# A four-layer graph network on one core: source numbers as 16-bit in PSUM, every fifth (seventh) edge tile by product, another order on TensorE

## The chip, the core and the metric

The kernel runs on one core of a Trainium2 chip. Its time is the device time of one execution in microseconds (us); three runs of the kernel before gave 4476.77, 4477.39 and 4479.55, a median of 4477.39 us.

The engines are TensorE (PE in the profile; PEld is its weight load), VectorE (DVE), ScalarE (ACT), GpSimd (POOL) and SyncE (SP). SBUF is the memory that all of them read, PSUM the one that TensorE writes its products to.

## The reference

A graph of 3125 nodes with 64 features and 103125 edges, sorted by target node (dst). Four layers follow each other, each with a residual and a layer norm. Layer 0 is graph attention. Layers 1 and 3 are propagations with the matrix of edge counts. Layer 2 is the one that this change touches; cut to what matters:

```python
for l in range(3):
    m = relu(concat([x[src], edge_attr]) @ msg_W[l] + msg_b[l])      # per edge
    aggr = segment_sum(m, dst) * inv_cnt                             # per node
    x = l2norm(relu(concat([aggr, x]) @ agg_W[l] + agg_b[l]))
    if l < 2:
        edge_attr = relu(concat([x[src], x[dst], edge_attr]) @ edge_W[l] + edge_b[l])
```

Per edge, the row of its source node must be fetched from a table; per node, the messages of its edges are summed.

## The kernel before

`edge_phase` (L1242) runs three times, as edge stages A, B and C (the tags at the ends of the names: e_rows0A, ps_mB). The edges are cut into T = 202 tiles of 512, four edges to each of 128 partitions (J = 4). A node-side product has been done ahead (`project_phase`), so a table row in DRAM already holds the source's part of the message, and in B and C that of the edge update as well.

Each engine walks over the tiles with `pipeline` (L45). It takes a list of (lag, step): in turn t the engine does each step for tile t - lag, in the order of the list. The turns are grouped in rounds of R: the first two rounds and the last tiles are written out, the others are a loop of R turns. R is also the number of buffers of most tiles (`ring`), and a step's `q` is its tile's place in the round. In A, R is 7, and the loop ends at round 25 (`stop`), after which the rest is written out; in B and C, R is 8. `halves` turns lags counted in half turns into whole ones and puts the even ones first. Order between engines is by semaphores: a step waits for a count of tiles.

**The steps of a tile in A.** SP loads 512 edges' features (`load`). ScalarE copies the tile's source numbers as an index (`take_index`, L1533). GpSimd gathers the table's rows with four indirect DMAs, 128 rows each (`gather`, L1410); it waits for the index and until the message R tiles back has been formed (`msg_pre`), whose buffer it fills. TensorE turns the edge features (`turn`, L1613); ScalarE evacuates them (`evacuate`, L1552); TensorE multiplies them with the weights (`messages`, L1652); VectorE adds the gathered rows (`add_message`, L1495); ScalarE applies relu (L1573); TensorE sums by target over a window of 20 nodes (`scatter`, L1664), and VectorE adds that to an accumulator (`add`, L1503) and makes the next one-hot matrix (`build`, L496). SP stores the edge features for B (`keep_features`).

**Tiles by product.** The last tile of each round is not gathered. Its source numbers are spread over all partitions by TensorE into PSUM (`spread_sources`, L1669), VectorE compares them with the node numbers of each of the 25 blocks of 128 nodes (`compare`, L1450, in B and C `compare_mixed`, L1472), which gives one-hot matrices in bf16, and TensorE multiplies each with the node rows, held as three bf16 parts (`pick`, L1691, `pick_mixed`, L1713): 25 x 4 products. VectorE sums the three parts (`collect`, L1457; `collect_mixed`, L1481). The blocks are dealt over the turns of a round: over all R in A (`cuts`: 3 or 4 each), over the first five (BUSY) in B and C. In B and C the result is turned, evacuated (`evacuate_picked`, L1540) and multiplied by the weights within `update` and `messages`.

**Counts in A.** Beside this, A turns the matrix of edge counts, which layer 3 needs: 25 x 25 blocks, up to four per turn until tile 175. ScalarE widens them (`widen_counts`, L1581), TensorE turns them (`turn_counts`, L1730), ScalarE narrows them (`keep_counts`, L1589), SP stores them; B loads them back in 25 parts (`load_counts`).

**More steps in B and C (L = 1).** The edge features are updated: TensorE `update` (L1628, L1629), VectorE `add_sources` (L1437), ScalarE relu (L1557), TensorE `turn_new` (L1643), ScalarE `evacuate_new` (L1568).

**The order on TensorE in A** is turn (lag 1), messages (1), scatter (2), turn_counts (3), pick (1), sources (0); ScalarE works one round position behind with `lead` = 2.

Of the kernel before, what the change touches and what calls it, by code (L numbers as in the profile page):

```python
# [4 lines left out]
F32, BF16, F16, I32 = mybir.dt.float32, mybir.dt.bfloat16, mybir.dt.float16, mybir.dt.int32  # L5
# [18 lines left out]
class Shapes:  # L24


    def __init__(self, n, e):
# [8 lines left out]
        self.NW = -(-n // W)  # L36
        assert self.T == self.TF + 1 and self.TR > 0 and self.T <= 512 and W >= H
# [7 lines left out]
def pipeline(eng, n, stages, ring=4, windows=None, stop=None):  # L45

# [19 lines left out]
    last = stop or (n - 1) // ring  # L66
    for t in range(2 * ring):
        turn(t // ring, t % ring)
    with eng.Fori(2, last) as i:
        for q0 in range(ring):  # L70
            turn(i, q0)
# [72 lines left out]
def setup_phase(nc, S, G, x, src, dst, copies):  # L144
# [7 lines left out]
    with ExitStack() as ctx:  # L152
# [18 lines left out]
        with nc.Block() as block:  # L171
# [20 lines left out]
            def _(pool):  # L192
# [6 lines left out]
                pool.iota(G.node_number[:, :], [[P, S.NB]], base=0, channel_multiplier=1, allow_small_or_imprecise_dtypes=True).then_inc(iotas, 1)  # L199
# [18 lines left out]
            def _(dve):  # L218
# [4 lines left out]
                dve.memset(G.src_f[:, S.T:, :], 0.0).then_inc(x_clear, 1)  # L223
# [1018 lines left out]
def edge_phase(nc, S, G, tag, table, target_table, w_edge, w_msg, edges, known=None, keep=None, counts=None, reload=None, parts=None, mixed=None):  # L1242
# [13 lines left out]
    with ExitStack() as ctx:  # L1256
# [3 lines left out]
        R = 7 if counts else 8 if mixed else 6  # L1260
# [27 lines left out]
        if parts is not None:  # L1288
# [3 lines left out]
            ps_src, ps_g = pb("ps_src"), [pb(f"ps_g{k}") for k in (0, 1)]  # L1292
            src_now = sb("e_src_now", [P, J], F32)
# [3 lines left out]
        if mixed:  # L1297
            mixed_parts, w_spread, w_bias = mixed
            LAST, BUSY = TURNS - 1, 5
# [3 lines left out]
            ps_src, ps_g = pb("ps_src"), [pb(f"ps_g{k}") for k in (0, 1)]  # L1303
            src_now = sb("e_src_now", [P, J], F32)
# [49 lines left out]
        with nc.Block() as block:  # L1354
            @block.sync
            def _(sp):
# [24 lines left out]
                def load_counts(t, q, i):  # L1381

                    if q == 0 and not (isinstance(i, int) and i >= CHUNKS):
                        n = S.NB * S.NP // CHUNKS
# [604 lines left out]
```

## Time and profile before

| | us |
|---|---|
| median of three runs | 4477.39 |
| profiled execution | 4476.62 |
| its span, first to last instruction | 4474.9 |
| TensorE busy | 3659.0 (82%) |
| VectorE busy | 3346.2 (75%) |
| GpSimd busy | 2824.9 (63%) |
| ScalarE busy | 1730.9 (39%) |

Busy time is that of one execution. Shares are of the whole span, a mean over stages with different limits; issuing and waiting are not counted as busy. Edge stages A, B and C take some 2700 us of the span; attention, the two propagations, norms and node updates take the rest.

### The profile page before, as it was taken

To read this page: it belongs to the slowest core of one execution; us is meant where nothing else is said; L and a number is where in the kernel's file an instruction comes from. 1 tells how busy PE (TensorE), PEld (TensorE's weight loads), DVE (VectorE), ACT (ScalarE), POOL (GpSimd) and SP (SyncE) were. 2 spreads that over 40 slices of the span, in tenths; PEclk is the share of its full clock that TensorE was granted. 3 is DMA by queue.
4 is the path that set the end of the run, shared out by engine and by line. 5 is a ranking of instruction groups with operands and counts; after the bars stand their busy time and mean duration, and the time that the engine had idled before them with its cause. 6 is when DMAs were issued, how large, how long until landed. Compare 5 with 4: busy or idle time off the path is not lost. (4 is left out here: it accounts for less than half of the span.)

```text
span 4474.9 us, 117290 instructions
## 1 busy us (share of the span) xinstructions
PE 3659.0 (82%) x33211; PEld 3218.9 (72%) x33211; DVE 3346.2 (75%) x9922; ACT 1730.9 (39%) x5922; POOL 2824.9 (63%) x2950
## 2 busy tenths in 40 slices
PE   2888888888596777777778888889878888888877
PEld 1677777777495666666657888888868888888777
DVE  5788888888755777777757777778757777877665
ACT  0555555555222444444423333333333333333320
POOL 0777777777102777777746777777737777777600
PEclk9899999999697999999978999999969999999979
DMA  1222222222001333333325444444433333333200
GB/s 28 36 35 34 35 34 34 34 34 33 13 2 33 99 99 100 100 97 100 100 68 134 126 127 125 128 126 126 124 94 88 85 85 86 87 85 85 67 1 9
DMA packets 397531, 328.62 MB, mean 73 GB/s; under 512 B 189041, under 2 KB 347048, under 8 KB 397370
## 3 DMA queue, kind: packets, MB, share of 16 engines
q0 software_dynamic: 93440, 143.92, 15.1%
q1 hardware_dynamic: 301322, 182.28, 14.3%
q8 instruction: 77, 1.26, 0.1%
q10 hardware_dynamic: 2608, 0.46, 0.1%
q14 instruction: 84, 0.69, 0.1%
HBM read 251.63 MB, written 74.75 MB: 73 GB/s over the span
## 5 line engine op out<-in xcount | busy, mean ns | idle before, releaser
L586 POOL DMA_INDIRECT s_rows<-table,s_index x808 | 780.3, 966 | 246.9 <-issue 220.9
L1087 PE MATMUL ps_p<-parts,adj 128*128 128x192 bf16 (+1 forms) x3750 | 335.3, 250 | 65.5 <-DVE parts L1165 62.8
L1087 PEld LDWEIGHTS ps_p<-parts,adj 128*128 128x128 fp8e4 x3750 | 322.2, 118 | 78.6 <-issue 41.0
L707 ACT ACTIVATE s_away<-iota_p,src_neg 128x128 f16<-128x128 f16 x808 | 255.3, 386 | 0.0
L769 PE MATMUL ps_counts<-s_ohkey,s_ohsrc 128*128 128x500 f16 x808 | 217.1, 393 | 41.5 <-issue 41.0
L615 DVE TENSOR_SCALAR s_ohkey<-iota_key,s_key 128x500 f16<-128x500 f16 x808 | 242.8, 361 | 0.0
L751 PE MATMUL ps_turned<-iota_key,iota_p 128*128 128x256 f16 x1212 | 179.4, 288 | 38.2 <-PEq L134 38.2
L636 DVE TENSOR_TENSOR adj<-adj,ps_counts 128x500 f32 x202 | 134.2, 664 | 52.1 <-issue 51.1
L751 PEld LDWEIGHTS ps_turned<-iota_key,iota_p 128*128 128x128 f16 x1212 | 125.0, 103 | 55.6 <-issue 38.3
L727 ACT ACTIVATE s_mdiag<-stack_id,s_mcol 80x20 f32<-80x20 f32 x202 | 62.5, 310 | 207.8 <-DVE s_mcol L642 207.8
L1410 POOL DMA_INDIRECT e_rows0C<-table_c,e_index0C x104 | 99.6, 958 | 67.4 <-ACT e_index3C L1533 36.0
L769 PEld LDWEIGHTS ps_counts<-s_ohkey,s_ohsrc 128*128 128x128 f16 x808 | 73.1, 107 | 95.4 <-issue 53.2
L1410 POOL DMA_INDIRECT e_rows0B<-src_table,e_index0B x104 | 99.4, 956 | 65.8 <-ACT e_index3B L1533 34.4
L810 PEld LDWEIGHTS ps_sums<-s_oh,s_msg 128*69 128x69 f32 x1616 | 135.9, 151 | 1.5 <-DVE acc L682 0.6
L1410 POOL DMA_INDIRECT e_rows0A<-src_table,e_index0A x116 | 109.5, 944 | 43.4 <-issue 32.9
L642 DVE TENSOR_REDUCE s_mcol<-ps_masked 80x1 f32<-80x512 f32 x202 | 136.0, 673 | 0.6 <-PE ps_masked L787 0.4
L810 PE MATMUL ps_sums<-s_oh,s_msg 128*69 128x20 f32 x1616 | 133.7, 219 | 0.5 <-DVE acc L682 0.5
L712 ACT ACTIVATE s_ohsrc<-s_away 128x512 f16<-128x512 f16 x202 | 127.2, 630 | 17.0
L1410 POOL DMA_INDIRECT e_rows4A<-src_table,e_index4A x116 | 109.6, 945 | 37.5 <-issue 36.0
L1410 POOL DMA_INDIRECT e_rows3A<-src_table,e_index3A x116 | 109.9, 947 | 35.4 <-issue 30.2
L1410 POOL DMA_INDIRECT e_rows5A<-src_table,e_index5A x116 | 109.8, 946 | 35.4 <-issue 33.8
L1410 POOL DMA_INDIRECT e_rows2A<-src_table,e_index2A x116 | 109.5, 944 | 35.5 <-issue 33.7
(999 smaller groups left out, 13525.2 us busy)
## 6 DMA issues: line engine op xcount, KB each, us to landing
s_rows<-table,s_index POOLq DMA_INDIRECT x808
adj<-turned_counts SPq DMA_DIRECT2D x25, 400.0 KB
s_ea<-in_edge_attr_dram SPq DMA_DIRECT2D x201, 32.0 KB
e_ea0A<-in_edge_attr_dram SPq DMA_DIRECT2D x29, 128.0 KB
e_ea1A<-in_edge_attr_dram SPq DMA_DIRECT2D x29, 128.0 KB
e_ea2A<-in_edge_attr_dram SPq DMA_DIRECT2D x29, 128.0 KB
e_ea3A<-in_edge_attr_dram SPq DMA_DIRECT2D x29, 128.0 KB
e_ea4A<-in_edge_attr_dram SPq DMA_DIRECT2D x29, 128.0 KB
```

The lines of the kernel that those rows point to most:

```text
L586: pool.indirect_dma_start(rows[q][:, j, :], None, table0, bass.IndirectOffsetOnAxis(ap=index[q][:, j:j + 1], axis=0)).then_inc(rows_in[q], 16)
L615: ins = dve.tensor_scalar(ohkey[q][j][:, :], G.iota_key[:, :], key[:, bass.ds(t, 1), j], None, ALU.is_equal)
L636: dve.tensor_tensor(window, window, ps_a[:, 0:S.NB * W], ALU.add).then_inc(adj_ok, 1)
L642: dve.reduce_max(mcol[q][:, :], ps_m[0:H * W, :], axis=AX.X).then_inc(mcol_ok, 1)
L707: ins = act.activation(away[q][:, j, :], G.iota_p[:, :], ACT.Abs, bias=G.src_neg[:, bass.ds(t, 1), j])
L712: act.activation(ohsrc[q][:, :, :], away[q][:, :, :], ACT.Relu, bias=1.0, scale=-1.0).then_inc(src_ok, 1)
L727: act.activation(mdiag[q][:, :], G.stack_id[0:H * W, :], ACT.Identity, scale=mcol[q][:, 0:1]).then_inc(mdiag_ok, 1)
L751: pe.matmul(out, G.iota_p[:, :], G.iota_key[:, 0:columns], start=True, stop=True)
L769: ins = pe.matmul(ps_a[:, 0:S.NB * W], ohsrc[q][:, j, :], ohkey[q][j][:, :], start=(j == 0), stop=(j == J - 1))
L810: ins = pe.matmul(ps_w[0:C0 + 1, 0:W], msg[q][:, j, :], oh[q][:, j, :], start=(j == 0), stop=(j == J - 1))
L1087: ins = pe.matmul(ps[n % NPS][:, 0:n_cols], weights[:, b, m * P:(m + 1) * P], parts[(k - 1) % 2][:, b, 0:n_cols], start=(b == 0), stop=(b ...
L1410: pool.indirect_dma_start(rows[q][:, j, :], None, table, bass.IndirectOffsetOnAxis(ap=index[q][:, j:j + 1], axis=0)).then_inc(rows_in[q], 16)
```

## The change

- The source numbers of a product tile are held as 16-bit floats, shifted by half the number of nodes (1600), so that they stay exact: a new tile src_h, made once in setup, and the node numbers they are compared with are shifted alike. `spread_sources` writes them by a 16-bit transpose (identity ident_h, also made in setup) into a 16-bit PSUM tile, and the compare reads that.
- R is 5 in A and 7 in B and C. So tiles 4, 9, 14, ... go by product in A (40 tiles), and 6, 13, ... in B and C (28 each). The rings get as short.
- In A TensorE's order is turn (lag 1), pick (1), scatter (2), messages (1), turn_counts (3), sources (0). ScalarE's `lead` in A is 3. In B and C ScalarE's `evacuate_picked` goes from the front of the turn behind relu_message.
- Counts in A: five blocks per turn until tile 125, with a PSUM tile of two banks; B loads them back in 28 parts.
- `pipeline` writes out as many rounds ahead of the loop as the longest lag asks for, and after `stop` it has a second loop without the counts.

```diff
-        R = 7 if counts else 8 if mixed else 6
+        R = 5 if counts else 7 if mixed else 6
...
-            ps_src, ps_g = pb("ps_src"), [pb(f"ps_g{k}") for k in (0, 1)]
-            src_now = sb("e_src_now", [P, J], F32)
+            ps_src = ctx.enter_context(nc.psum_tensor("ps_src" + tag, [P, 1024], F16))
+            ps_g = [pb(f"ps_g{k}") for k in (0, 1)]
+            src_now = sb("e_src_now", [P, J], F16)
...
-            LAST, BUSY = TURNS - 1, 5
+            LAST, BUSY = TURNS - 1, min(TURNS - 2, 5)
...
-            assert 4 * R >= S.NB and S.NB * R + 6 <= S.T
-            wide = three(lambda q: sb(f"e_wide{q}", [P, 4, P], BF16))
-            turned_u8 = ring(lambda q: sb(f"e_turned{q}", [P, 4 * P], mybir.dt.uint8))
-            ps_c = pb("ps_c")
+            PERC = -(-S.NB // R)
+            assert S.NB * R + 6 <= S.T
+            wide = three(lambda q: sb(f"e_wide{q}", [P, PERC, P], BF16))
+            turned_u8 = ring(lambda q: sb(f"e_turned{q}", [P, PERC * P], mybir.dt.uint8))
+            ps_c = ctx.enter_context(nc.psum_tensor("ps_c" + tag, [P, -(-PERC // 4) * 512], F32))
...
-            group = lambda q: (4 * q, min(4 * q + 4, S.NB))
-            unturned = lambda t: not (isinstance(t, int) and t >= S.NB * R)
+            group = lambda q: (S.NB * q // R, S.NB * (q + 1) // R)
+            unturned = lambda t: not (S.late or isinstance(t, int) and t >= S.NB * R)
...
-            assert S.NB * S.NP % CHUNKS == 0
+            CHUNK = -(-S.NB * S.NP // CHUNKS)
...
-                        ins = dve.tensor_scalar(hot[b][:, :, :].rearrange("p j e -> p (j e)"), ps_src[:, :], G.node_number[:, b:b + 1], None, ALU.is_equal)
+                        ins = dve.tensor_scalar(hot[b][:, :, :].rearrange("p j e -> p (j e)"), ps_src[:, 0:CH], G.node_number[:, b:b + 1], None, ALU.is_equal)
...
-                        act.copy(src_now[:, :], G.src_f[:, LAST, :]).then_inc(src_taken, 1)
+                        act.copy(src_now[:, :], G.src_h[:, LAST, :]).then_inc(src_taken, 1)
...
-                lead = 2
+                lead = 3 if counts else 2
...
-                pipeline(act, S.T, ([(2, evacuate_picked)] if mixed else []) + [(0, take_index)] + halves(stages + [(message_at, relu_message)], lead) +
-                         ([(4, widen_counts), (6, keep_counts)] if counts else []), TURNS, stop=stop)
+                pipeline(act, S.T, [(0, take_index)] + halves(stages + [(message_at, relu_message)], lead) +
+                         ([(2, evacuate_picked)] if mixed else []) + ([(4, widen_counts), (6, keep_counts)] if counts else []), TURNS, stop=stop, S=S)
...
-                        ins = pe.matmul(ps_src[:, j * P:(j + 1) * P], src_now[:, j:j + 1].broadcast_to([P, P]), G.ident[:, :], start=True, stop=True)
+                        ins = pe.transpose(ps_src[:, j * P:(j + 1) * P], src_now[:, j:j + 1].broadcast_to([P, P]), G.ident_h[:, :])
...
-                pipeline(pe, S.T, halves(stages + [(messages_at, messages), (scatter_at, scatter)]) + ([(3, turn_counts)] if counts else []) +
-                         ([(1, pick), (0, sources)] if parts is not None else []) +
-                         ([(1, pick_mixed), (0, sources_mixed), (0, turn_picked)] if mixed else []), TURNS, stop=stop)
+                ordered = halves(stages + [(messages_at, messages), (scatter_at, scatter)])
+                if parts is not None:
+                    ordered = [(turn_at // 2, turn), (1, pick), (scatter_at // 2, scatter), (messages_at // 2, messages)]
+                pipeline(pe, S.T, ordered + ([(3, turn_counts)] if counts else []) + ([(0, sources)] if parts is not None else []) +
+                         ([(1, pick_mixed), (0, sources_mixed), (0, turn_picked)] if mixed else []), TURNS, stop=stop, S=S)
...
+                link(dve.tensor_scalar(G.src_h[:, 0:S.T, :], src_f[:, :, :], -float(S.half), None, ALU.add))
                 dve.wait_ge(ident_ok, 1)
                 link(dve.tensor_copy(G.ident_bf[:, :], G.ident[:, :]))
+                link(dve.tensor_copy(G.ident_h[:, :], G.ident[:, :]))
```

## Rows read from the trace of the kernel before

**Rows 1.** Busy times by stretch: edge stages A, B and C.

```profile
core 0: us, PE busy (x) PEld busy (x) DVE busy (x) ACT busy (x) POOL busy (x), PEclk, DMA share, GB/s
1425.00:2305.00 880.00, 649.52 (x6468) 557.14 (x6467) 635.42 (x1359) 399.16 (x978) 657.74 (x696) 0.96 0.38 98
2365.00:3266.00 901.00, 799.16 (x7541) 744.62 (x7542) 694.44 (x1676) 290.04 (x1051) 683.87 (x708) 0.95 0.45 126
3334.00:4237.00 903.00, 800.98 (x7570) 745.81 (x7569) 694.65 (x1679) 290.26 (x1050) 686.37 (x708) 0.95 0.32 86
```

**Rows 2.** Groups by line, A's gathers: busy us, mean ns, idle before.

```profile
L1410 POOL DMA_INDIRECT e_rows5A<-src_table,e_index5A x116 | 109.8, 946 | 35.4 <-issue 33.8 <-ACT e_index1A L1533 0.9 <-DVE e_msg0A L1495 0.3
```

**Rows 3.** Order of time, GpSimd: first and last gather of A, B (start, us).

```profile
1425.31 0.99 POOL L1410 DMA_INDIRECT e_rows0A<-src_table,e_index0A  x1 [0.84 <-ACT e_index3A L1533]
...
2303.71 0.94 POOL L1410 DMA_INDIRECT e_rows5A<-src_table,e_index5A  x1 [0.30 <-issue]
...
2365.93 0.95 POOL L1410 DMA_INDIRECT e_rows0B<-src_table,e_index0B  x1 [34.40 <-ACT e_index3B L1533]
...
3264.38 0.94 POOL L1410 DMA_INDIRECT e_rows1B<-src_table,e_index1B  x1 [0.30 <-issue]
```

**Rows 4.** Waits, 2450 to 3200 us: total us, times, longest.

```profile
DVE e_new_2B L1437 <- DMA e_rows6B<-src_table,e_index6B: 43.9, 16, 4.3
...
DVE e_new_1B L1437 <- DMA e_rows5B<-src_table,e_index5B: 15.4, 10, 2.0
```

**Rows 5.** Order of time, TensorE, in one round of A.

```profile
1910.95 0.52 PE L1691 MATMUL ps_g0A<-node_partsA,e_hot14A 128*128 128x192 bf16 x2
...
1917.82 1.08 PE L1669 MATMUL ps_srcA<-ident,e_src_nowA 128*128 128x128 f32 x8
...
1924.94 0.71 PE L1652 MATMUL ps_mA<-weights,e_featT_0A 128*128 128x128 f32 x4 [1.43 <-DVE e_msg3A L1495]
1925.57 0.64 PE L1664 MATMUL ps_wA<-e_oh6A,e_msg3A 128*64 128x20 f32 x8
...
1926.38 0.33 PE L1691 MATMUL ps_g0A<-node_partsA,e_hot0A 128*128 128x192 bf16 x2
...
1927.70 0.27 PE L1613 MATMUL ps_tA<-ident,e_ea1A 128*128 128x128 f32 x1
...
1928.65 0.71 PE L1652 MATMUL ps_mA<-weights,e_featT_1A 128*128 128x128 f32 x4 [0.56 <-ACT e_featT_1A L1552]
...
1930.46 0.23 PE L1730 MATMUL ps_cA<-ident_bf,e_wide3A 128*128 128x128 bf16 x1 [0.53 <-ACT e_turned5A L1589]
```

**Rows 6.** Order of time, VectorE, in the same round of A.

```profile
1923.32 0.56 DVE L1457 TENSOR_REDUCE e_rows6A<-ps_g0A 128x128 f32<-128x384 f32 x1 [1.65 <-PE ps_g1A L1691]
...
1924.38 0.42 DVE L1495 TENSOR_TENSOR e_msg3A<-ps_mA,e_rows6A 128x256 f32<-128x256 f32 x1
...
1924.96 0.74 DVE L1450 TENSOR_SCALAR e_hot4A<-ps_srcA,node_number 128x512 bf16<-128x512 f32 x1
1925.62 0.73 DVE L1450 TENSOR_SCALAR e_hot5A<-ps_srcA,node_number 128x512 bf16<-128x512 f32 x1
```

**Rows 7.** Costliest groups on the page, of the attention stage.

```profile
L586 POOL DMA_INDIRECT s_rows<-table,s_index x808 | 780.3, 966 | 246.9 <-issue 220.9
...
L615 DVE TENSOR_SCALAR s_ohkey<-iota_key,s_key 128x500 f16<-128x500 f16 x808 | 242.8, 361 | 0.0
...
L636 DVE TENSOR_TENSOR adj<-adj,ps_counts 128x500 f32 x202 | 134.2, 664 | 52.1 <-issue 51.1
```

**Rows 8.** Order of time, VectorE and TensorE, in one round of B.

```profile
2815.80 0.40 DVE L1437 TENSOR_TENSOR e_new_2B<-ps_u0B,e_rows2B 128x256 f32<-128x256 f32 x1
...
2820.32 0.40 DVE L1437 TENSOR_TENSOR e_new_3B<-ps_u0B,e_rows3B 128x256 f32<-128x256 f32 x1
...
2816.46 0.46 PE L1628 MATMUL ps_u0B<-e_winbd_3B,e_ohT3B 80*128 80x128 f32 x2 [0.40 <-DVE e_new_2B L1437]
```

**Rows 9.** Order of time, VectorE, in setup.

```profile
51.44 0.58 DVE L284 TENSOR_SCALAR src_neg<-src_r 128x808 f32<-128x808 f32 x1
```

**Rows 10.** Order of time, GpSimd, in the round of B.

```profile
2816.72 1.12 POOL L1410 DMA_INDIRECT e_rows4B<-src_table,e_index4B  x1 [0.30 <-issue]
```

More of the change, by code:

```diff
@@ L36, in __init__ @@
         self.NW = -(-n // W)
+        self.late = False
+        self.half = self.NP // 2
+        assert self.half <= 2048
         assert self.T == self.TF + 1 and self.TR > 0 and self.T <= 512 and W >= H
@@ L42, in later, with pipeline @@
     return not (isinstance(t, int) and t < ring)
-def pipeline(eng, n, stages, ring=4, windows=None, stop=None):
+def pipeline(eng, n, stages, ring=4, windows=None, stop=None, S=None):
+    lead = 1 + -(-max(lag for lag, _ in stages) // ring)
+    lead = max(lead, 2)
     def turn(i, q0):
@@ L64, in turn, with rounds @@
                 step(ring * i + (q0 - lag), q, i + borrow)
-    last = stop or (n - 1) // ring
-    for t in range(2 * ring):
-        turn(t // ring, t % ring)
-    with eng.Fori(2, last) as i:
-        for q0 in range(ring):
-            turn(i, q0)
+    def rounds(first, last):
+        with eng.Fori(first, last) as i:
+            for q0 in range(ring):
+                turn(i, q0)
+    last = (n - 1) // ring
+    for t in range(lead * ring):
+        turn(t // ring, t % ring)
+    if stop:
+        rounds(lead, stop)
+        for t in range(ring * stop, ring * min(stop + lead, last)):
+            turn(t // ring, t % ring)
+        if stop + lead < last:
+            S.late = True
+            rounds(stop + lead, last)
+            S.late = False
+    else:
+        rounds(lead, last)
     for t in range(ring * last, n + max(lag for lag, _ in stages)):
@@ L1302, in edge_phase @@
             hot = [sb(f"e_hot{b}", [P, J, P], BF16) for b in range(2 * PER)]
-            ps_src, ps_g = pb("ps_src"), [pb(f"ps_g{k}") for k in (0, 1)]
-            src_now = sb("e_src_now", [P, J], F32)
+            ps_src = ctx.enter_context(nc.psum_tensor("ps_src" + tag, [P, 1024], F16))
+            ps_g = [pb(f"ps_g{k}") for k in (0, 1)]
+            src_now = sb("e_src_now", [P, J], F16)
             picked_x, picked_xT = idle[:, 0:C].rearrange("p (j c) -> p j c", j=J), idle[:, C:2 * C]
@@ L1383, in load_counts @@
                     if q == 0 and not (isinstance(i, int) and i >= CHUNKS):
-                        n = S.NB * S.NP // CHUNKS
-                        sp.dma_start(reload[1][:, bass.ds(i * n, n)], reload[0][:, bass.ds(i * n, n)]).then_inc(reloaded, 16)
+                        n = S.NB * S.NP - CHUNK * i if isinstance(i, int) and i == CHUNKS - 1 else CHUNK
+                        sp.dma_start(reload[1][:, bass.ds(i * CHUNK, n)], reload[0][:, bass.ds(i * CHUNK, n)]).then_inc(reloaded, 16)
                 pipeline(sp, S.T, [(0, load)] + ([(R - 1 if L else 4, keep_features)] if keep is not None else []) +
-                         ([(6, store_counts)] if counts else []) + ([(R, load_counts)] if reload else []), TURNS, stop=stop)
+                         ([(6, store_counts)] if counts else []) + ([(R, load_counts)] if reload else []), TURNS, stop=stop, S=S)
                 if reload:
@@ L1411, in gather @@
                             ap=index[q][:, j:j + 1], axis=0)).then_inc(rows_in[q], 16)
-                pipeline(pool, S.T, [(0, gather)], TURNS, stop=stop)
+                pipeline(pool, S.T, [(0, gather)], TURNS, stop=stop, S=S)
             @block.vector
@@ L1506, in _ @@
                          halves([(sources_at[k], add_sources(k)) for k in range(L)] + [(message_at, add_message), (1, build), (add_at, add)]) +
-                         ([(0, compare)] if parts is not None else []) + ([(0, compare_mixed), (0, collect_mixed)] if mixed else []), TURNS, windows, stop)
+                         ([(0, compare)] if parts is not None else []) + ([(0, compare_mixed), (0, collect_mixed)] if mixed else []), TURNS, windows, stop, S)
                 dve.wait_ge(added, S.T)
@@ L1526, in take_index @@
                             act.sem_inc(indexing, 1)
-                            act.copy(src_now[:, :], G.src_f[:, bass.ds(t + R, 1), :].rearrange("p o j -> p (o j)")).then_inc(src_taken, 1)
+                            act.copy(src_now[:, :], G.src_h[:, bass.ds(t + R, 1), :].rearrange("p o j -> p (o j)")).then_inc(src_taken, 1)
                         return
@@ L1836, in gnn_program @@
         G.ident, G.ident_bf = sb("ident", [P, P], F32), sb("ident_bf", [P, P], BF16)
+        G.ident_h = sb("ident_h", [P, P], F16)
         G.blockmask = sb("blockmask", [P, J, 1], F32)
```

11 lines of the change are left out of this document (6 added, 5 removed).

## The prediction

> **What bounds the kernel now.** I read, in this order, the busy times by stage, the groups of the gathers, the order of time on GpSimd, the order of time on TensorE and VectorE inside one round, and the waits. The change touches three stages, edge stages A, B and C, which take 880, 901 and 903 us of the span [rows 1]. TensorE is busiest in all three (650, 799 and 801 us), but it is not what paces them. GpSimd does nothing there but issue gathers. One costs 0.946 us busy and 0.305 us of issue in front of it (35.4 us over 116), so 1.25 us, and nearly all the idle time of the group is that issue [rows 2]. A has 696 gathers between 1425.31 and 2304.65 us: 879.3 us, against 696 x 1.25 = 870, so all its pauses together are 9 us. B has 708 between 2365.93 and 3265.32: 899.4 us or 1.270 us each [rows 3]. Its issue gaps are the same and its gathers a bit longer: 683.9 us busy over 708 is 0.966. C is like B (686.4 us over 708) [rows 1]. So each stage lasts as long as its queue of gathers. That the others keep up is seen in B's waits: VectorE waits for gathered rows 43.9 + 15.4 us in 750 us [rows 4].
>
> The margin is small, and this decides whether fewer gathers pay. In A one turn of TensorE at full clock is: messages 0.63 (1924.94 to 1925.57), scatter and four counts 0.81 (to 1926.38), 16 pick products 1.32 (to 1927.70, 0.0825 each), the two turns of edge features, then 0.56 idle until ScalarE has evacuated them; ahead of the counts it often waits another 0.53 for ScalarE [rows 5]. Together 4.1 us, against 4.3 that GpSimd gives a tile (six of seven are gathered, 6 x 5 / 7). A seventh or fifth tile taken off the gathers without shortening this turn would bring little.
>
> **The change part by part.**
>
> *Gathers.* T is 202 tiles. In A every fifth tile (q = 4: 40 tiles) goes by product instead of every seventh (28), so 162 x 4 = 648 gathers, 48 fewer: 48 x 1.25 = 60.0 us. In B and C every seventh (28) instead of every eighth (25): 696 gathers, 12 fewer each: 12 x 1.270 = 15.2 us in each, 30.5 in both.
>
> *Pauses in A.* 9 us now, from 0.5 us at round starts up to 2 us. They are bounded at 0 and, by the larger number of rounds (40 to 28), at 13. Since TensorE gets more slack (below) I take 3, so 6 us are gained.
>
> *The compare.* Source numbers now stand as 16-bit in PSUM, output is bf16. Now a compare starts every 0.66 us (1924.96 to 1925.62) and is 0.74 long [rows 6]. A 500-element operation on 32-bit PSUM takes 0.664 us [rows 7], one on 256 elements 0.42 [rows 6], so an element costs 1.0 ns and the 512 of the compare some 0.52. The nearest rows on both sides: the 32-bit compare itself, 0.66 (no gain), and the 16-bit SBUF to SBUF compare of 500 elements at 0.361 long [rows 7], that is, some 0.38 less. If two elements go per step, 0.26 goes away: 0.40 between starts. I take 0.40 as it lies between these ends; both are kept.
> The row shows that 16-bit helps from SBUF only. The Trainium skill, "VectorE: DVE Perf Modes", section "Why PSUM operands drop a tier", says that a PSUM operand limits VectorE to the two-elements mode and to one for 32-bit. By its cycle table (120 + 512/2 cycles) the estimate would be 0.39 us; had it ruled out the two-elements mode, the 4408 us of the first rival would stand. No row here has a 16-bit source in PSUM.
>
> *VectorE in A.* Per round of five: 25 compares, five times the 0.58 from message to first compare (1924.38 to 1924.96), and 1.06 for the two reductions of the product tile (1923.32 to 1924.38) [rows 6]. 25 x 0.40 + 2.9 + 1.06 = 14.0 us, against 16 x 1.25 = 20.0 us of gathers. At 0.66 it would be 20.5.
>
> *TensorE in A.* Per turn five blocks: picks 20 x 0.0825 = 1.65; a fifth count 0.055 (128 columns against a pick's 192) onto the 0.81; messages 0.63; turns 2 x 0.115 (as the eight passes of the spread, which take 1.08): 3.37 us. The new order is turn, pick, scatter, messages. The evacuation for which it idled 0.56 us [rows 5] now lies beside 1.65 us of picks. Scatter needs the relu of its message: VectorE adds right after the previous turn's messages (0.4), ScalarE does evacuation and relu by about 1.2 to 1.7 us of the turn, and scatter comes at 1.86. With evacuations moved one turn later in ScalarE's order, the eviction of the counts falls in the same turn as they are made, and the 0.53 us wait [rows 5] goes, since the previous ones are out long before. What is late next is the gather. If that cover is gone, a turn costs 0.56 + 0.53 more, 4.46. Source spread: eight passes, 0.92 us, once per round [rows 5]; the four 16-bit ones cost between 0.22 (as counts do) and 0.92; I take 0.25, since they move 16-bit data as the counts do. The pick of the first block waits for the reductions, which VectorE ends about 0.1 us late. A round: 5 x 3.37 + 0.35 = 17.2 us, against 20.0. ScalarE has 399 us of work in 880 [rows 1] and gets no more blocks, only wider ones.
>
> *The ring in A* is 5 instead of 7. A gather may start once the message five tiles back has its rows added; between lie at least the 15 us of three or four tiles' gathers, and the tile after a product one is at most 2 us late (two turns of 3.4 in 5 us). The wait is queued in front of all of GpSimd's work, yet it is met each time. Behind SP's waits (loads, feature and count stores) the ring leaves four turns, 16 us.
>
> *B and C.* On pick turns VectorE starts the same instruction every 4.52 us (2815.80, 2820.32), and TensorE waits 0.40 us for it [rows 8]: VectorE paces them. 5 x 0.26 off its 4.52 makes 3.2, so TensorE's 4.12 rules there. A round of eight takes 35.6 us (899.4 / 25.25); of it 59.3 / 750 is waiting for rows, 2.8 us: 32.8 without. Five times 0.40, 0.6 of source spread and one turn without picks come off. That turn is worth 799 / 25.25 = 31.6 of TensorE, less 100 picks (8.25) and the spread (0.92), over eight: 2.8 us. 32.8 - 2.0 - 0.6 - 2.8 = 27.4 us, against 24 x 1.27 = 30.5 of gathers. Gathers still rule.
>
> *TensorE's clock* is granted at 0.95 to 0.96 [rows 1]: at the lower level, 1.2 GHz, two pick products show 0.52 us instead of 0.33 [rows 5]. The share of 4 to 5% costs 0.8 us of a round in A and 1.4 in B; both fit the margins of 2.8 and 3.1.
>
> *Setup* gets one conversion of 128x808 and one copy of the identity, chained: 0.58 [rows 9], and for the copy at most as much, I take 0.25, with the links 0.9 us. Other edits (wider count blocks, another cut of the reload, more unrolled rounds) lie beside the gathers; uncovered, I put them at 0 to 3 us.
>
> **Sum.** A: 60.0 + 6 = 66; B and C: 30.5; setup: -0.9. 95.6 us. The profiled execution took 4476.6 us (span 4474.9), 0.8 under the median of 4477.4. 4476.6 - 95.6 = 4381.0 us.
>
> **Rivals.**
>
> *The compare keeps its 0.66 us.* Then VectorE paces A: 20.5 us a round and some 0.3 of waits at the spread, 20.8 x 40.4 = 840 us instead of 813: 4408 us. B and C still have 32.8 - 2.8 = 30.0 against 30.5. For it: no row has a 16-bit PSUM source. Against: the 16-bit SBUF row.
>
> *The lockstep of TensorE, VectorE and ScalarE replaces the gathers as the bound.* If one of the two waits in A stays and the clock falls as often as now, a turn is 3.45 + 0.55 + 0.2 = 4.2 us, A is 848 us: 4416 us. For it: today this chain is as long as the gathers. Against: the order takes out just these waits. In B and C alone it would cost up to the 30.5 us: 4411.
>
> *Gathers get longer, slower than before.* VectorE's faster compare might hold up the gathers' issue on GpSimd. One such place is visible in B: 1.12 us instead of 0.94 beside VectorE's work [rows 10]. If half of all 2040 gathers were lengthened by 0.18, 184 us would be added: 4565 us; from one in four on (92 us) the gain is gone. Against it: in the attention stage 808 gathers run beside 16-bit compares from SBUF, and take 0.966 us [rows 7], 20 ns more than in A. I give it little.
> The Trainium skill, "SBUF — State Buffer", section "Who interferes with whom", says that VectorE's two-port modes hold GpSimd's port for a whole instruction, and others with at most one SBUF input don't. By it the PSUM compare would cost the gathers nothing, and 4381 stands.
>
> **How the numbers follow.** Forecast 0.72 (its own range 4371 to 4394, from pauses 0 to 13, edits 0 to 3 and half a round of slack lost at stage ends), compare unchanged 0.08, lockstep 0.13, gathers longer 0.07, of it 0.05 above and 0.02 at about today's time. The range 4368 to 4412 takes in the forecast, the first rival and B and C without gain. A measurement tells 0.2% (9 us) from no change. Faster 0.93, same 0.02, slower 0.05.
>
> **What would show it.** 648, 696 and 696 gathers at 1.25 to 1.27 us, and A's from first to last in about 813 us. Compares near 0.47 us long (0.74: first rival). In A no idle time on TensorE ahead of messages until ScalarE's evacuation, and VectorE often waiting for gathered rows; if instead GpSimd waits for an index or a message, the lockstep has taken over. The forecast is wrong if A takes over 830 us, or if B and C don't both lose 15 us.

## The result, and where the time went

The changed kernel takes 4419.64 us (median, 4418.48 to 4424.73) against 4477.08 us (4471.02 to 4479.55) before, a ratio of 0.9874, 95% interval 0.9859 to 0.989. It is 57 us faster. I had forecast 4381 us, with a range of 4368 to 4412. The profiled execution took 4419.33 us, its span is 4417.4 us.

First the page of the changed kernel: the queue that carries instructions, then costly groups (busy us, mean ns, idle before them), the attention stage's and one of A's gathers.

```profile
q14 instruction: 168, 1.38, 0.1%
L600 POOL DMA_INDIRECT s_rows<-table,s_index x808 | 784.0, 970 | 304.9 <-issue 218.8
L650 DVE TENSOR_TENSOR adj<-adj,ps_counts 128x500 f32 x202 | 134.2, 664 | 117.6 <-issue 115.6
L1427 POOL DMA_INDIRECT e_rows3A<-src_table,e_index3A x160 | 150.9, 943 | 48.8 <-issue 48.2
```

The last row is what the change was made of: A's gathers, fewer, at the old price (943 + 305 ns), and with nothing but issue in front of them [rows 2]. The second and third rows lie in the attention stage, whose code the diff does not touch. Its gathers wait 304.9 us instead of 246.9, and VectorE's add into `adj` 117.6 instead of 52.1 [rows 7]. The page names no semaphore as what ended VectorE's wait.

The order of time on GpSimd gives each stage by its first and last gather. The first row is the attention stage's last, then A, B and C's first.

```profile
1197.02 0.94 POOL L600 DMA_INDIRECT s_rows<-table,s_index  x1 [0.30 <-issue]
1492.47 1.00 POOL L1427 DMA_INDIRECT e_rows0A<-src_table,e_index0A  x1 [0.84 <-ACT e_index4A L1533]
2301.59 0.94 POOL L1427 DMA_INDIRECT e_rows1A<-src_table,e_index1A  x1 [0.30 <-issue]
2364.14 0.95 POOL L1427 DMA_INDIRECT e_rows0B<-src_table,e_index0B  x1 [34.45 <-ACT e_index3B L1550]
3236.37 0.94 POOL L1427 DMA_INDIRECT e_rows5B<-src_table,e_index5B  x1 [0.30 <-issue]
3304.19 0.95 POOL L1427 DMA_INDIRECT e_rows0C<-table_c,e_index0C  x1 [35.87 <-ACT e_index3C L1550]
```

Against [rows 3], and C's first gather at 3334.39 before:

| from | before | after | change | forecast |
|---|---|---|---|---|
| start to A's first gather | 1425.3 | 1492.5 | +67.2 | +0.9 |
| A's first to B's first | 940.6 | 871.7 | -69.0 | -66 |
| B's first to C's first | 968.5 | 940.1 | -28.4 | -15.2 |
| C's first to the end of the span | 1140.5 | 1113.2 | -27.3 | -15.3 |
| sum | 4474.9 | 4417.4 | -57.5 | -95.6 |

So the three edge stages gained 125 us, more than forecast, and a stretch whose code was not changed gave 67 us back. Of these, 62 lie between the first and the last gather of the attention stage (1025.3 us before, 1087.0 after); the other 5 lie behind it and were not followed up.

Inside A nearly all is as worked out. TensorE, one turn, then VectorE, in order of time:

```profile
1900.34 0.71 PE L1669 MATMUL ps_mA<-weights,e_featT_0A 128*128 128x128 f32 x4
1900.89 0.44 PE L1747 MATMUL ps_cA<-ident_bf,e_wide3A 128*128 128x128 bf16 x5
1901.28 0.27 PE L1631 MATMUL ps_tA<-ident,e_ea1A 128*128 128x128 f32 x1
1902.88 0.33 PE L1708 MATMUL ps_g1A<-node_partsA,e_hot9A 128*128 128x192 bf16 x2
1903.16 0.61 PE L1681 MATMUL ps_wA<-e_oh0A,e_msg0A 128*64 128x20 f32 x8
1903.71 0.71 PE L1669 MATMUL ps_mA<-weights,e_featT_1A 128*128 128x128 f32 x4
...
1905.13 0.47 DVE L1467 TENSOR_SCALAR e_hot15A<-ps_srcA,node_number 128x512 bf16<-128x512 f16 x1
1905.52 0.47 DVE L1467 TENSOR_SCALAR e_hot16A<-ps_srcA,node_number 128x512 bf16<-128x512 f16 x1
...
1909.45 0.42 DVE L1512 TENSOR_TENSOR e_msg2A<-ps_mA,e_rows2A 128x256 f32<-128x256 f32 x1 [2.29 <-DMA e_rows2A<-src_table,e_index2A]
```

From one messages row to the next are 3.37 us (1900.34 to 1903.71), with no idle time ahead of either; before there were 0.56 and 0.53 [rows 5]. Compares start every 0.39 us and are 0.47 long, against 0.66 and 0.74 [rows 6]. VectorE then waits 2.29 us for gathered rows, which is how an engine looks that is no longer in the way.

Now the stage that lost. First the kernel before: its instruction queue on the page, and two adds on VectorE in order of time (start, length, idle before).

```profile
q14 instruction: 84, 0.69, 0.1%
...
319.33 0.68 DVE L636 TENSOR_TENSOR adj<-adj,ps_counts 128x500 f32 x1 [4.28 <-issue]
420.04 0.68 DVE L636 TENSOR_TENSOR adj<-adj,ps_counts 128x500 f32 x1 [4.41 <-issue]
```

The same place after, with TensorE and ScalarE beside the second gap, and a gather:

```profile
271.69 0.68 DVE L650 TENSOR_TENSOR adj<-adj,ps_counts 128x500 f32 x1 [5.22 <-issue]
328.39 0.68 DVE L650 TENSOR_TENSOR adj<-adj,ps_counts 128x500 f32 x1 [8.02 <-issue]
381.58 0.68 DVE L650 TENSOR_TENSOR adj<-adj,ps_counts 128x500 f32 x1 [5.01 <-issue]
...
329.17 0.57 PE L783 MATMUL ps_counts<-s_ohkey,s_ohsrc 128*128 128x500 f16 x1 [7.54 <-issue]
329.25 0.21 ACT L748 ACTIVATE s_arg<-s_arg 128x16 f32<-128x16 f32 x1 [7.62 <-DVE s_arg L681]
...
442.56 1.26 POOL L600 DMA_INDIRECT s_rows<-table,s_index  x1 [5.90 <-DVE s_msg L688]
```

The add is the first step in VectorE's turn. Before, VectorE stopped there for 1.2 and 4.3 us in turn, once per round of ten tiles (some 50 us). After, it stops for 4.9 and 8.2 us in turn, 3.8 us more each time. The start times show who is late: VectorE starts again at 328.39, ScalarE and TensorE 0.8 us behind it. From 200 us to near the end of the stage (1130 and 1190 us) the instruction queue carried 7 packets before and 92 after, of 8.2 KB each. VectorE's messages then come too late for the gathers' ring (5.90 us of idle time on GpSimd). The diff's only addition to VectorE's program ahead of that loop are two setup instructions. Their rows say nothing of such a price:

```profile
51.92 0.58 DVE L297 TENSOR_SCALAR src_h<-src_f 128x808 f16<-128x808 f32 x1
...
52.80 0.23 DVE L300 CAST ident_h<-ident 128x128 f16<-128x128 f32 x1
```

The attention stage's first gather starts at 110.06 us instead of 109.76: they cost 0.3 us in place. But they move VectorE's loop, 344 instructions long, two instructions further in its program. That became the theory.

VectorE's own small instructions show what a stop is made of. COMPARE_BRANCH is the jump back at the end of the loop, FUSED_REGOPS the next instruction, at the loop's start. TENSOR_LOAD fetches the node windows' bases from SBUF into registers, once per round (`windows.load`), ahead of the add. First the kernel before, then the changed one at the 8 us stop, then what the instruction queue carried from 319 to 324 us in the changed kernel:

```profile
L69 DVEq COMPARE_BRANCH  x1: 56/56/56, 366.7 to 366.7; - x1
L69 DVEq FUSED_REGOPS  x1: 85/85/85, 367.0 to 367.0; - x1
L91 DVEq TENSOR_LOAD <-base_cur x1: 1353/1353/1353, 367.1 to 367.1; - x1
...
L68 DVEq COMPARE_BRANCH  x1: 69/69/69, 319.8 to 319.8; - x1
L68 DVEq FUSED_REGOPS  x1: 85/85/85, 323.4 to 323.4; - x1
L103 DVEq TENSOR_LOAD <-base_cur x1: 4496/4496/4496, 323.6 to 323.6; - x1
...
q14 instruction: 2, 0.02, 1.6%
```

Before, the instruction behind the jump follows within 0.2 to 0.3 us. In the changed kernel it follows after 3.5 to 4.0 us at each of the loop's 17 jumps back, and each time two packets of the instruction queue start within 1.4 us of the jump. The load takes 1.35 and 4.50 us in turn in both kernels, and that is why the stops alternate; why the load does so is open. So the 4.3 us of before are a register load, and what the changed kernel adds is a wait for code behind each jump.

### The profile page after: what moved, and what is told of

Same layout as the page of the kernel before. It is cut to its first block and busy times, and to the rows that moved or that the text cites. A ratio compares the mean times of both kernels' runs of the same rounds, so it can differ in the third digit from the quotient of the medians.

```text
span 4417.4 us, 121266 instructions
## 1 busy us (share of the span) xinstructions
PE 3749.7 (85%) x34827; PEld 3328.0 (75%) x34827; DVE 3018.8 (68%) x10410; ACT 1730.5 (39%) x5847; POOL 2737.4 (62%) x2878
## 3 DMA queue, kind: packets, MB, share of 16 engines
q0 software_dynamic: 91136, 140.77, 15.2%
q8 instruction: 76, 1.25, 0.1%
## 5 line engine op out<-in xcount | busy, mean ns | idle before, releaser
L600 POOL DMA_INDIRECT s_rows<-table,s_index x808 | 784.0, 970 | 304.9 <-issue 218.8
L1101 PE MATMUL ps_p<-parts,adj 128*128 128x192 bf16 (+1 forms) x3750 | 333.2, 249 | 65.5 <-DVE parts L1179 62.7
L650 DVE TENSOR_TENSOR adj<-adj,ps_counts 128x500 f32 x202 | 134.2, 664 | 117.6 <-issue 115.6
L1427 POOL DMA_INDIRECT e_rows1A<-src_table,e_index1A x164 | 155.8, 950 | 50.0 <-issue 49.1
L1427 POOL DMA_INDIRECT e_rows0A<-src_table,e_index0A x164 | 154.8, 944 | 50.5 <-issue 45.7
L1427 POOL DMA_INDIRECT e_rows2A<-src_table,e_index2A x160 | 151.3, 946 | 48.8 <-issue 45.7
L1427 POOL DMA_INDIRECT e_rows3A<-src_table,e_index3A x160 | 150.9, 943 | 48.8 <-issue 48.2
L1427 POOL DMA_INDIRECT e_rows0C<-table_c,e_index0C x116 | 111.2, 959 | 70.9 <-ACT e_index3C L1550 35.9
L1427 POOL DMA_INDIRECT e_rows0B<-src_table,e_index0B x116 | 110.1, 949 | 69.5 <-ACT e_index3B L1550 34.4
L801 PEld LDWEIGHTS ps_masked<-ident,s_masked 128*80 128x80 f32 x808 | 98.8, 126 | 48.8 <-issue 10.6
```

Of the source, the lines that this page charges most:

```text
L600: pool.indirect_dma_start(rows[q][:, j, :], None, table0, bass.IndirectOffsetOnAxis(ap=index[q][:, j:j + 1], axis=0)).then_inc(rows_in[q], 16)
L650: dve.tensor_tensor(window, window, ps_a[:, 0:S.NB * W], ALU.add).then_inc(adj_ok, 1)
L801: ins = pe.transpose(ps_m[0:H * W, j * P:(j + 1) * P], masked[q][:, j, :, :].rearrange("p h w -> p (h w)"), G.ident[:, :])
L1101: ins = pe.matmul(ps[n % NPS][:, 0:n_cols], weights[:, b, m * P:(m + 1) * P], parts[(k - 1) % 2][:, b, 0:n_cols], start=(b == 0), stop=(b ...
L1427: pool.indirect_dma_start(rows[q][:, j, :], None, table, bass.IndirectOffsetOnAxis(ap=index[q][:, j:j + 1], axis=0)).then_inc(rows_in[q], 16)
```

## Experiments: the place of a loop

**Two instructions alone, and none of them.** e1 adds to the kernel before just these, their results unread:

```diff
+                link(dve.tensor_scalar(G.src_h[:, :, :], src_f[:, :, :], -2048.0, None, ALU.add))
                 dve.wait_ge(ident_ok, 1)
                 link(dve.tensor_copy(G.ident_bf[:, :], G.ident[:, :]))
+                link(dve.tensor_copy(G.ident_h[:, :], G.ident[:, :]))
```

> The kernel before with nothing of the change but two more VectorE instructions in the setup (16-bit source numbers, 16-bit identity), whose results nobody reads; the attention stage's loop on VectorE then begins two instructions later in the program. Theory, placement of VectorE's attention loop in the instruction stream: the attention stage lengthens by 66 to 69 us as in the changed kernel, 4477 + 0.9 + 67 = about 4545 us, and the loop shows idle gaps without a releaser of 5 and 8 us in every round of ten tiles. Rival, something else of the change reaches the attention stage (shifted node numbers, other places of the tiles in SBUF): 4478 us, gaps as before, 4.3 us every second round.

e2 is the changed kernel with both made behind the attention stage, in the small phase that keeps x for the edge stages (and taken out of the setup):

```diff
@@ keep_x_phase
             dve.tensor_copy(G.x0[:, :, :], G.x[:, :, :]).then_inc(done, 1)
-            dve.wait_ge(done, 1)
+            dve.tensor_scalar(G.src_h[:, 0:S.T, :], G.src_f[:, :, :], -float(S.half), None, ALU.add).then_inc(done, 1)
+            dve.tensor_copy(G.ident_h[:, :], G.ident[:, :]).then_inc(done, 1)
+            dve.wait_ge(done, 3)
```

> The changed kernel with the same two instructions made behind the attention stage, ahead of edge stage A, so that VectorE's program up to and through the attention loop counts as many instructions as before. Placement: the attention stage is as before (last of its gathers about 1135 us), A, B and C as after, so 4419.6 - 67 = about 4352 us. Rival: the attention stage stays 67 us longer, 4420 us.

e1 took 4539.65 us (4538.75 to 4540.2) against 4473.05 of the kernel before beside it, 1.0151 (1.0134 to 1.0168): two instructions of 0.8 us together cost 67 us. e2 took 4352.48 us (4347.6 to 4358.37), 0.9729 (0.9713 to 0.9746), 67 us less than the changed kernel. Order of time on VectorE in e1:

```profile
269.13 0.68 DVE L638 TENSOR_TENSOR adj<-adj,ps_counts 128x500 f32 x1 [4.79 <-issue]
325.37 0.68 DVE L638 TENSOR_TENSOR adj<-adj,ps_counts 128x500 f32 x1 [8.11 <-issue]
```

and in e2, where the old rhythm is back:

```profile
316.38 0.68 DVE L648 TENSOR_TENSOR adj<-adj,ps_counts 128x500 f32 x1 [4.42 <-issue]
418.71 0.68 DVE L648 TENSOR_TENSOR adj<-adj,ps_counts 128x500 f32 x1 [4.40 <-issue]
```

The rival (node numbers shifted, tiles at other places in SBUF) falls: e1 has the old node numbers and the loss, e2 the new ones without it. In e1 the instruction behind the jump follows after 3.5 to 3.9 us, in e2 after 0.2.

**Where the edges lie.** On e2, one-element memsets in VectorE's idle time of setup move the loop by a chosen number of instructions:

```diff
+                for k in range(PAD):
+                    dve.memset(G.pad[0:1, k:k + 1], 0.0)
                 link = Chain(dve, vch)
```

> e2 with 64 one-element memsets on VectorE in its idle time at the start of setup (VectorE waits 14.9 us there for the edge lists), so the attention loop (344 instructions) begins 64 later. Placement with fetches in large aligned blocks: two instructions later it crossed an edge, so 64 later it still lies across it: gaps in every round, about 4420 us. Rival, only the one place two later is bad: 4352 us.

> e2 with 128 such memsets. If the edges lie 256 instructions apart, the loop now lies in two blocks with room on both sides: no gaps at all, about 4330 to 4352 us. If they lie 128 apart (the fetches of the trace are 8.2 KB each), it is as in e2: 4352 us with gaps of 4.3 us every second round. If the length of the loop alone mattered, all three of e2, e3 and e4 would be equal.

> e2 with 76 one-element memsets in the setup. Theory, blocks of 256 instructions of which VectorE holds two, and a loop of 344: it fits in two blocks unless it begins 169 to 255 behind a block's edge, so the bad starts are 87 in a row; the first is 1 or 2 behind e2's, the last 87 or 88 behind. 76 is bad: the attention stage's gathers spread over 1055 to 1087 us, the total is 4370 to 4420. Rival, the edges lie 128 apart or the bad region is shorter than 76: 4353 us.

> e2 with 100 one-element memsets. By the theory of blocks of 256 and a loop of 344 this start is good again: gathers over about 1035 us, 4353 us in all, gaps of 4.4 us every second round. Rival, the cost falls off gradually with the distance (67 us at 2, 50 at 64, 0 at 128): some 20 us longer, 4375.

> e2 with 258 one-element memsets, one block of 256 more than the changed kernel's shift of two. Theory: the same place in a block, so the same gaps as in the changed kernel (5 and 8 us in turn, every round), attention gathers over 1085 to 1089 us, 4352 + 50 to 67, and up to 4 us for the memsets that do not fit in VectorE's 14.9 us of idle time: 4402 to 4423. Rival, no period of 256: 4353 to 4357.

| moved by | kernel | total us | attention gathers, first to last | stops on VectorE, in turn | from the jump to the next instruction |
|---|---|---|---|---|---|
| 0 | e2 | 4352.5 | 1037.5 | 1.2 and 4.4 | 0.2 |
| 2 | changed kernel | 4419.6 | 1087.0 | 4.9 and 8.2 | 3.5 to 4.0 |
| 64 | e3 | 4402.5 | 1067.0 | 3.8 and 6.9 | 2.7 to 3.1 |
| 76 | e9 | 4401.7 | 1066.6 | 3.7 and 6.9 | 2.7 to 3.0 |
| 100 | e10 | 4358.5 | 1020.5 | 1.2 and 4.3 | 0.3 |
| 128 | e4 | 4354.6 | 1037.1 | 1.2 and 4.4 | 0.2 |
| 258 | e11 | 4415.7 | 1083.7 | 4.9 and 8.1 | 3.5 to 3.7 |

Bad at 2, 64 and 76, good at 0, 100 and 128, and at 258 as at 2: the order of time in e11 repeats e1's pair.

```profile
268.00 0.68 DVE L650 TENSOR_TENSOR adj<-adj,ps_counts 128x500 f32 x1 [4.87 <-issue]
324.13 0.68 DVE L650 TENSOR_TENSOR adj<-adj,ps_counts 128x500 f32 x1 [8.07 <-issue]
```

That fits a period of 256 instructions with two blocks of 256 held at a time. A loop of 344 fits in two unless it begins in the last 87 places of a block, and the bad starts found lie between 1 and 99 behind e2's. A fall with the distance, the rival of e10, would have given 4375 us; e10 took 4358.5, and its jumps are followed within 0.3 us. But these seven places fit a period of 128 with three blocks held just as well: there too 87 starts in a row are bad, from 1 or 2 behind e2's. The two part at moves between some 130 and 215 (at 192, say, good by the first and bad by the second), and no run stands there. So it is shown that the place decides and that a bad place comes back; the length of the period is argued.

Two figures came out otherwise than I had expected: e3 took 4402 us, not 4420, and e4 kept e2's stops, which I had expected with edges 128 apart only. The price inside the bad stretch is not the same everywhere (67 us at its start, 50 at 64 and 76). In e3 and e9 one packet starts within a stop behind the jump, in the changed kernel, e1 and e11 two, and the stop is some 0.8 us shorter; over 17 rounds that is 14 of the 17 us.

The Trainium skill, "Runtime: NRT & Kernel Launch", section "Instruction fetch mechanics", says that most engines hold two blocks of 256 instructions, and that a jump to code outside them must fetch it first. The stops behind the jump, with a packet in each, agree with the second part; the first is one of the two lengths that fit. The jumps and what follows from them cost VectorE 64.5 us more idle time ahead of the add (115.6 against 51.1 us of issue).

**The loop written out.** In e12 the attention stage's instructions of VectorE stand in a row, 5710 of them, without a jump back:

```diff
     last = (n - 1) // ring
+    if flat:
+        for t in range(n + max(lag for lag, _ in stages)):
+            turn(t // ring, t % ring)
+        return
```

> e2 with VectorE's attention loop written out (5710 instructions in a row, no branch back); the other engines keep their loops. Theory, the gaps come from the jump back: without it none is left, neither the 4.4 us every second round nor any other, and the stage ends 0 to 17 us sooner (GpSimd's waits for VectorE's messages are 17.1 us in e2): 4335 to 4352. Rival, fetching in a row can't keep up either, or fetches delay the gathers: gaps every block of instructions, 4352 or more.

It took 4376.96 us (4369.7 to 4382.59), slower than e2 by 24 us: a miss. The order of time on VectorE:

```profile
317.76 0.68 DVE L652 TENSOR_TENSOR adj<-adj,ps_counts 128x500 f32 x1 [3.15 <-issue]
425.26 0.68 DVE L652 TENSOR_TENSOR adj<-adj,ps_counts 128x500 f32 x1 [3.15 <-issue]
```

A gap of 3.1 us stays at the old places, every second round. It can't be VectorE's jump, which is gone. It is the register load, which is still there; here it begins while VectorE has 1.6 us of work left:

```profile
L107 DVEq TENSOR_LOAD <-base_cur x1: 4499/4499/4499, 313.0 to 313.0; - x1
```

Code in a row comes without a stop: from 300 to 1100 us 33 packets start, one for every 121 to 136 of VectorE's instructions, so a packet of 8.2 KB holds 128 of them. The same section of the Trainium skill calls the crossing of a block in order mostly hidden, and that agrees.

VectorE's idle time ahead of the add falls from 53.5 to 30.6 us, but the stage does not gain by it, as GpSimd did not wait for VectorE in e2 either: its 247.2 us of idle time ahead of 808 gathers are 0.306 each, the plain issue. The 17.1 us of waits that I counted on were part of it. What grew are the gathers: 815.7 us busy against 792.2 in e2, 23.5 us more, and the stage is 23.2 us longer. 125 of them are longer than 1.0 us (64 in e2). 106 of these begin beside VectorE's one-hot product (L625), which has one input in SBUF and one in PSUM, and those within 0.02 us of its start take 1.46 us on average. Why that place is dear is open, and so the miss is explained by size and place, not by a cause. The good placements differ by the gathers too: in e10, with 30 long ones, they are busy 775.3 us, 17 less than in e2, and the stage is 17 us shorter.

## Experiments: the terms of the forecast

All four stand on e2, so the attention stage is in a good place in each.

**The compare with 32-bit numbers again** (e5: src_h, src_now and ps_src in 32 bits, the spread by 32-bit products).

```diff
-            ps_src = ctx.enter_context(nc.psum_tensor("ps_src" + tag, [P, 1024], F16))
+            ps_src = ctx.enter_context(nc.psum_tensor("ps_src" + tag, [P, 512], F32))
-                        ins = pe.transpose(ps_src[:, j * P:(j + 1) * P], src_now[:, j:j + 1].broadcast_to([P, P]), G.ident_h[:, :])
+                        ins = pe.matmul(ps_src[:, j * P:(j + 1) * P], src_now[:, j:j + 1].broadcast_to([P, P]), G.ident[:, :], start=True, stop=True)
```

> e2 with the source numbers in 32 bits again, in SBUF and PSUM (source spread by four 32-bit products), all else of the change kept. Theory, VectorE then paces A and ties with the gathers in B and C: a round of A is 25 x 0.66 + 2.9 + 1.1 + 0.3 = 20.8 us instead of 20.0, so A's gathers spread over 840 us instead of 809; B and C stay within 0 to 12 us each of 872 us. Total 4352 + 31 + 0 to 24 = 4383 to 4407. Rival, the width of the compare is worth nothing since the gathers pace all three: 4352. If the longer gathers of B and C before came from the 32-bit compare's timing, they are back here (over 60 of 696 above 1.0 us).

4435.54 us (4433.81 to 4439.0), so the 16 bits are worth 83 us on top of all else, not 31 to 55. A's gathers spread over 845.1 us with 31 pauses of 36 us in all, like the one in the row below. B's and C's took 892.9 and 892.8 instead of 872.3 and 873.5, with 78 and 81 gathers over 1.0 us. Another 8 us lie between A's last gather and B's first (71.1 against 62.7) and were not followed up.

```profile
1902.99 0.94 POOL L1425 DMA_INDIRECT e_rows0A<-src_table,e_index0A  x1 [1.53 <-ACT e_index0A L1548]
```

**What makes a gather long.** The kernel before, in B: a gather and what VectorE does at that time.

```profile
2412.70 1.25 POOL L1410 DMA_INDIRECT e_rows2B<-src_table,e_index2B  x1 [0.30 <-issue]
...
2412.72 0.41 DVE L1425 TENSOR_TENSOR y<-e_win2B,blockmask 80x256 f32<-80x256 f32 x1
```

All 63 gathers of B before that took over 1.0 us began within 0.05 us of this window product (80x256, both inputs in SBUF) or inside it; none of the others was long. Those that began with the product (35 within 0.05 us) took 1.23 us on average, those 0.2 us into it 1.02. Before, VectorE paced the turns and met the gathers at this phase again and again. After, it is early and waits, the products fall elsewhere, and 27 are long. The two kernels differ in rings too; e5, with the new rings and the 32-bit numbers, has the long ones back. So the width of the numbers sets the phase. That it does so by the compare's length is argued: e5 lengthens the source spread as well.
The Trainium skill, "SBUF — State Buffer", section "Who interferes with whom", says that a VectorE instruction with two SBUF inputs contends with a GpSimd instruction that reads SBUF. The 63 rows agree. The long gathers of e12 beside L625 are another matter, as that product has one input in SBUF.

**TensorE's old order in A** (e6).

```diff
-                if parts is not None:
-                    ordered = [(turn_at // 2, turn), (1, pick), (scatter_at // 2, scatter), (messages_at // 2, messages)]
-                pipeline(pe, S.T, ordered + ([(3, turn_counts)] if counts else []) + ([(0, sources)] if parts is not None else []) +
+                pipeline(pe, S.T, ordered + ([(3, turn_counts)] if counts else []) + ([(1, pick), (0, sources)] if parts is not None else []) +
```

> e2 with TensorE's order in A as before (turn of features, messages, scatter, picks). Theory A: only the wait for the evacuation is back, 0.56 us a turn, 3.93 us a turn and 20.0 a round with the spread: a tie with the gathers, 4352 to 4365. Theory B: both waits are back, 4.46 us a turn, 22.6 a round, A 915 us instead of 809: 4458. I expect between them, about 4375, with idle on TensorE ahead of the messages.

4425.72 us (4418.77 to 4437.74): 73 us more, where I had expected some 23. Order of time, TensorE, then GpSimd:

```profile
1905.13 0.71 PE L1667 MATMUL ps_mA<-weights,e_featT_1A 128*128 128x128 f32 x4 [0.70 <-ACT e_featT_1A L1567]
...
1909.31 0.71 PE L1667 MATMUL ps_mA<-weights,e_featT_2A 128*128 128x128 f32 x4 [0.64 <-ACT e_featT_2A L1567]
...
1904.31 0.94 POOL L1425 DMA_INDIRECT e_rows0A<-src_table,e_index0A  x1 [3.08 <-ACT e_index0A L1548]
```

A turn is 4.18 us (1905.13 to 1909.31) with 0.64 of it ahead of the messages, between the 3.93 and the 4.46 of the two theories, and once a round there are 1.43 us more, for the product tile's message. GpSimd pauses 42 times, 61.4 us in all, and A's gathers take 870.0 us, 60 more than in e2; 9 us more lie behind them, up to B's first. So without the new order the fifth tile by product brings A almost nothing: 648 gathers take as long as 696 do in e7, and only 8 us less than in the kernel before (878.4).

**A ring of seven in A** (e7).

```diff
-        R = 5 if counts else 7 if mixed else 6
+        R = 7 if counts or mixed else 6
```

> e2 with a ring of seven tiles in A as before (every seventh tile by product), the 16-bit numbers and the new order kept. Theory: A is paced by 696 gathers at 1.25 us without pauses, 870 us from first to last against 809 in e2: 4352 + 61 = 4413, and A's nine us of pauses before stay gone. Rival: the fewer gathers gave nothing and the faster chain did all: 4352. B and C unchanged.

4408.2 us (4406.45 to 4413.19), 56 more than e2, against 61 expected. A has 696 gathers over 867.8 us without a pause between them, instead of 16 (9.7 us). The pauses went with the 16-bit numbers and the new order; the 48 gathers are worth 57.4 us (867.8 to 810.4).

**Every sixth tile in B and C** (e8: `R = 5 if counts else 6`).

> e2 with every sixth tile by product in B and C instead of every seventh: 676 gathers each, 20 fewer, so 25 us less in each if the gathers still pace: 4302. TensorE is busy 27.8 us per round of seven in the changed kernel (805.35 over 28.9), less a turn of 2.8: 25.0 us for a round of six against 25.1 of gathers. Rival, TensorE is the bound from here on, and its clock dips and waits add 1 to 2 us a round of 33.7: B and C at 860 to 910 us, 4330 to 4425. I expect 4325.

4336.04 us (4333.55 to 4341.34), 0.9687 of before (0.9661 to 0.9712), the fastest of all; I had expected 4325. B's 676 gathers take 865.4 us, 7 less than 696 did, not 25, with 23 pauses. The busy times of B, then a wait of 2450 to 3100 us (us in all, times, longest):

```profile
2296.00:3162.00 866.00, 823.17 (x8333) 771.44 (x8331) 618.85 (x1888) 281.14 (x1061) 643.02 (x675) 0.99 0.44 128
...
DVE y L1496 <- PE ps_g1B L1728: 77.1, 25, 3.1
```

TensorE is busy 823 of 866 us and VectorE waits for its picks. So TensorE now paces B and C together with the gathers, and one tile more by product brings little.

## Why the forecast was wrong

**The step that failed** is "*Setup* gets one conversion of 128x808 and one copy of the identity, chained ... 0.9 us", together with "Other edits ... uncovered, I put them at 0 to 3 us". In place the pair cost 0.3 us; by moving VectorE's attention loop to a place where each jump back waits for code it cost 67. I priced an added instruction only by its length, and took a stage whose code is unchanged to take unchanged time. None of the rivals had a mechanism outside A, B and C. The trace of the kernel before had no sign of it: the 51.1 us with "issue" as releaser in the group row of the add [rows 7] are the register loads, and behind its jumps VectorE went on within 0.3 us. What could be known was that a loop of 344 instructions lies behind the added ones, and that it jumps back 17 times.

**The term that was mis-sized**: B and C, 12 x 1.270 = 15.2 us each. Measured are 28.4 and 27.3. Twelve gathers are 15 us of it; the long ones were the rest. I had taken 1.270 as a gather's price in B, when it was 1.25 and a meeting with VectorE. Over 0.945 us each, B's gathers had 14.8 us of such time before and C's 17.3; after, 3.6 and 4.9. What remains, 2 us in B and nothing in C, lies behind the last gather. The rival "gathers get longer" had the right place, the row of 1.12 us beside VectorE's work [rows 10], and the wrong sign: with 16-bit numbers fewer became long.

The two errors have opposite signs. Without the first, which is e2, the time is 4352.5 us, 28 below the forecast and below its range of 4368 to 4412 too. That the measured time lies only 39 us off, and near the 4416 of the lockstep rival, is chance: in the changed kernel no chain of TensorE, VectorE and ScalarE paced A.

**What held.** A: 48 x 1.25 and 6 of pauses, 66 us; measured 69.0, since no pause between gathers is left. Its gathers from first to last 813 forecast, 809.1 measured. The compare: 0.40 taken, 0.39 measured. The Trainium skill's table in "VectorE: DVE Perf Modes", section "The TRN2 errata — SBUF-src ops pay a fixed extra latency per instruction", had led to the same 0.39 as an estimate. TensorE's turn 3.37, measured 3.37, and both waits gone. The source spread, 0.25: in e6 it starts at 1916.57 and the next instruction at 1916.79, 0.22. That B and C stay with the gathers held as well: neither has a pause between gathers in the changed kernel. The first rival (compare unchanged) was priced at 4408, 27 us above the forecast; e5 shows that it would have cost 83, as it left out the long gathers and put A at 840 us where 845.1 came. The lockstep rival names what the new order avoids: with the old one (e6) A is 870 us.

As bookkeeping of the table above: 4381.0, and 66.3 for the attention stage, - 3.0 in A, - 13.2 in B and - 12.0 in C, are 4419.1, against 4419.3 of the profiled execution.

## What to carry to other kernels

An instruction added to an engine's program moves every loop behind it. Where an engine's loop is some hundreds of instructions long (344 here), look, before and after each edit, at the time from its jump back to the next instruction and at the packets of the instruction queue. Where they rise, move the loop by padding in idle time, or place set-up work behind it. Idle time with "issue" as releaser can be a register load; the engine's small instructions tell. A mean duration that is a few per cent above the usual one is often two prices mixed: split it before multiplying by it. And where several engines run nearly level, taking work off one pays only if the others' turns are shortened too (A's gathers take 870.0 us in e6 and 810.4 with the order changed).

## What the runs showed of the hardware

- Two instructions of 0.58 and 0.23 us added 67 us, by their number alone (e1); 256 more put the loop back into the same bad place (e11), 98 more into a good one (e10). Behind the jump of a loop of 344 instructions VectorE went on after 0.2 to 0.3 us in the good places and after 2.7 to 4.0 in the bad ones.
- A packet of the instruction queue is 8.2 KB, and in e12 one starts for every 121 to 136 instructions of VectorE. The changed kernel moved 92 of them in the attention stage, five a round, and VectorE's wait behind the jump lasts 3.5 to 4.0 us, though the queue is busy 0.1% of the span.
- The register load of a round's window bases takes 1.35 and 4.50 us in turn, in every kernel here; it, and not the jump, makes the stops of 1.2 and 4.4 us in the good places.
- A two-input product on VectorE from SBUF of 0.41 us lengthens a gather that starts with it by 0.28 us on average in B before (1.23 against 0.945), one that starts after its end not at all.
- A compare of 16-bit numbers in PSUM takes 0.39 us between starts, of 32-bit ones 0.66 (512 elements, bf16 out).
